# Eight-layer gated transformer kernel: the interleaving of two lanes on five engines, and the filler matmuls, chosen anew

**Trace summary.** One profiled execution on the slowest core, in us unless ns is written; L12 is line 12 of the kernel. 1 busy time (PEld: TensorE's weight loads), 2 busy tenths in 40 slices (PEclk: granted clock), 3 DMA queues, 4 the chain that ended last, 5 costly groups with the idle time before them and its releaser, 6 DMA issues.

```text
span 334.8 us, 6439 instructions; the slowest of 8 cores (324.8 to 334.8 us)
## 1 busy us (share of the span) xinstructions
PE 280.9 (84%) x2460; PEld 201.4 (60%) x2460; DVE 217.9 (65%) x717; ACT 170.3 (51%) x482; POOL 20.0 (6%) x30
## 2 busy tenths in 40 slices
PE   0679999989998899999969799789878787878676
PEld 0433445668775445577758698676746345666466
DVE  3337556699976665575964764133677877679984
ACT  1432676324235685577956785615453224434940
POOL 3000000000000000000000000000022100021000
PEclk9985599999999999999987999999979999997999
DMA  7999200000000000033874654641000000000001
GB/s 162 319 344 343 89 0 2 2 0 1 2 0 0 2 1 2 2 104 61 222 178 114 139 161 129 131 131 26 2 0 2 1 0 0 2 0 1 0 2 31
DMA packets 39693, 22.68 MB, mean 68 GB/s; under 512 B 33776, under 2 KB 37104, under 8 KB 39408
## 3 DMA queue, kind: packets, MB, share of 16 engines
q1 hardware_dynamic: 39664, 22.29, 24.6%
HBM read 16.25 MB, written 6.03 MB: 67 GB/s over the span
## 4 chain that ended last, share of the span: by engine, by line
PE 47%; DVE 27%; DMA 9%; ACT 8%; issue 4%; POOL 2%; SPq 2%; POOLq 0%; ACTq 0%; DVEq 0%
PE banks L338 5%; PE banks L402 5%; DMA w_sb<-weights 4%; PE banks L457 4%; PE banks L541 4%; PE banks L288 4%; ACT PP L814 3%; DVE nm L1157 3%; PE banks L335 2%; DMA gt<-sel_d 2%; PE banks L496 2%; PE banks L349 2%; PE banks L568 2%; DMA gt<-mix_d 1%; POOL mv L1721 1%
## 5 line engine op out<-in xcount | busy, mean ns | idle before, releaser
L814 ACT ACTIVATE PP<-banks,nm 128x128 f32<-128x128 f32 x196 | 55.1, 387 | 23.7 <-DVE nm L1157 13.7
L1157 DVE TENSOR_REDUCE nm<-banks 128x4 f32<-128x512 f32 (+1 forms) x50 | 33.0, 676 | 33.0 <-PE banks L338 29.2
L402 PE MATMUL banks<-w_sb,PP 128*128 128x128 f32 x192 | 31.4, 294 | 8.0 <-ACT PP L821 4.8
L288 PE MATMUL banks<-identb 128*128 128x256 bf16 x196 | 34.8, 285 | 2.3 <-ACT PP L972 0.9
L402 PEld LDWEIGHTS banks<-w_sb,PP 128*128 128x128 f32 x192 | 23.2, 150 | 16.1 <-ACT PP L821 6.6
L1721 POOL TENSOR_TENSOR mv<-mv,half 128x2 f32<-128x2 f32 x20 | 14.2, 709 | 271.0 <-DVE mv L1054 271.0
L288 PEld LDWEIGHTS banks<-identb 128*128 128x128 bf16 x196 | 18.4, 104 | 14.7 <-issue 8.2
L821 ACT ACTIVATE PP<-banks 128x512 f32<-128x512 f32 (+1 forms) x34 | 20.6, 616 | 6.3 <-PE banks L402 5.2
L457 PE MATMUL banks<-w_sb,qk 128*128 128x128 f32 x160 | 21.8, 277 | 0.7 <-DVE qk L1312 0.7
L457 PEld LDWEIGHTS banks<-w_sb,qk 128*128 128x128 f32 x160 | 20.0, 192 | 1.6 <-DVE qk L1312 1.2
L338 PE MATMUL banks<-qk,gs 32*128 32x512 f32 x64 | 20.9, 733 | 0.0
(11 more groups left out here) (283 smaller groups left out, 562.3 us busy)
## 6 DMA issues: line engine op xcount, KB each, us to landing
w_sb<-weights SPq DMA_DIRECT2D x1, 5599.0 KB, 32.1
w_sb<-weights SPq DMA_DIRECT2D x1, 2764.5 KB, 14.6
va<-v_d SPq DMA_DIRECT2D x4, 512.0 KB, 4.3
o_d<-oa SPq DMA_DIRECT2D x8, 256.0 KB, 3.5
va<-o_d SPq DMA_DIRECT2D x4, 512.0 KB, 4.2
pv_d<-PP SPq DMA_DIRECT2D x4, 256.0 KB, 2.9
oa<-pv_d SPq DMA_DIRECT2D x4, 256.0 KB, 3.9
v_d<-PP SPq DMA_DIRECT2D x2, 512.0 KB, 4.3
```

Source lines behind the costliest of these rows:

```text
L288: pe.matmul(bank(k, n)[:, cols(c, T)], identb[:, :], bc(identb[:, :], 1, G), start=True, stop=True, skip_group_check=True)
L402: e = pe.transpose(bank(k, 2)[:, cols(j)], P[k][:, 512 * (u % 2) + 128 * j:][:, 0:128], ident)
L814: e = act.activation(P[k][:, 512 * (u % 2) + 128 * j:][:, 0:128], bank_[:, cols(j)], ACT.Exp, bias=nm[k][:, m:m + 1])
L1157: e = dve.tensor_reduce(m, b3(scores[:, 0:maps * 128], maps), AX.X, ALU.max, negate=True)
```

**Old kernel.**

| what | us |
|---|---|
| median of 3 runs (all: 333.89, 334.48, 347.07) | 334.48 |
| span of the profiled execution, slowest core (core 5) | 334.8 |
| spans of the eight cores | 324.8 to 334.8 |
| PE busy on core 5 (matmuls, 2460) | 280.9 (84%) |
| DVE busy | 217.9 (65%) |
| ACT busy | 170.3 (51%) |
| POOL busy | 20.0 (6%) |

**Task.**

```python
# x: (32, 128, 128) fp32; each line is one layer; every layer is computed on layernorm(x)
x = x + tanh(g_xattn[0]) * L0_xattn(layernorm(x), ctx, ctx, mask, ...)   # A0: 16 heads of width 8, softmax
x = x + tanh(g_ffn[0])   * L0_ffn(layernorm(x), ...)                     # M0: 8 experts, top 2, and 2 shared
x = x + tanh(g_xattn[1]) * L1_xattn(layernorm(x), ctx, ctx, mask, ...)   # A1: as A0, with biases
x = x + tanh(g_ffn[1])   * L1_ffn(layernorm(x), ...)                     # SW: attention, value and output experts chosen per head
x = x + tanh(g_xattn[2]) * L2_xattn(layernorm(x), ctx, ctx, ...)         # ML: gated linear attention (mLSTM), 4 heads
x = x + tanh(g_ffn[2])   * L2_ffn(layernorm(x), ...)                     # CF: quantised linear, depthwise conv, silu, quantised linear
x = x + tanh(g_xattn[3]) * L3_xattn(layernorm(x), ctx, ctx, ...)         # WA: one-head attention and a feed-forward part
x = x + tanh(g_ffn[3])   * L3_ffn(layernorm(x), ...)                     # M3: 16 experts of width 64, groups, top 4, and a shared one
```

**Modification.** All five strings in `ORDERS` are replaced, so that the two lanes' pieces follow each other in another order on every engine, and with them all numbers in `SPARES`, which now add up to 308 (110 in lane 0, 198 in lane 1). Every piece, its instructions and its semaphores are the same; only their place in the streams, and the number of fillers at each place, differ. In the new PE string the last 23 digits have one 1, and the last 14 are all 0; in the old one only the last three are 0 in a row.

```diff
--- before.py
+++ after.py
@@ -40,43 +40,43 @@
 
 ORDERS = dict(
     PE=(
-        "1000001000110001011001000101010001001101101011111001010101100011010011001100101000101000000100010111"
-        "1011110101110111011101001001010011000100110101010000101110111110110100000000101000000010011110111111"
-        "1101111101010001000111000011010110001010111101101101010100101010100011111111000001100101001101011010"
-        "10111010000010111111000010111000110010101110000010000111001011111011011101111000"
+        "0101110010110011011100001010000101001000011010101111010100001101100110110011011000000000010000011110"
+        "0111110111111101010110100011100101011010010110110010011001111011010011011011001000011101011110110100"
+        "1100001001111011111000111101110011100101000010010100010101110011011000010110010011111101010101100001"
+        "10110110100001111010110000111011111111111010101000101101100000000100000000000000"
     ),
     ACT=(
-        "1000001010001101010001001101101111000101000101010100111011111100000010110011001101001000110111110100"
-        "0000000010000000001001101111011110101110111111000110111100001110010000111101111101100100001111110000"
-        "110110001001110111000001111100011001100111001000101111"
+        "0111001101010110001000011000110110101000010011101100001101111100011010011010101100100110011011101011"
+        "1001001001111010001111011011100110011000001110101111000111001011111100100000100000101101110010011001"
+        "111101010100011011100001100011110011111110000000000000"
     ),
     DVE=(
-        "0100110000011000111000110100111000100011001101000000100100001100110101101111000111110001100111001111"
-        "0011111100011000111000111000111000110000001001101000011011011000111111010101000001101100010100110110"
-        "1110011111111010000000110010001110110111001110100110001001011110001111101010110001011010000101010100"
-        "1010101011010101101011101011110010"
+        "0001111100111000100011000110100100011011001000100011101101110000011001000111100100011011001110101011"
+        "0111110011000111000111000111011010110100111110010110110010110000010111101000111001111111010110111001"
+        "1000000000110010011111111000110110011000001111101011001001110001000101000001011101011111111111011100"
+        "1101111000000001000000010000010000"
     ),
     POOL=(
-        "0101010101001101010011"
+        "0101011010110101011000"
     ),
     SP=(
-        "00000000010111011101110001001100011111111001"
+        "110100111001010101101010111111001000000010"
     ),
 )
 
 
 SPARES = (
     (
-        0, 0, 4, 4, 12, 1, 0, 0, 1, 0, 0, 0, 3, 0, 0, 0, 0, 0, 0, 0, 0, 0, 2, 0, 0, 0, 1, 0, 0, 0,
-        0, 0, 0, 0, 0, 0, 0, 0, 2, 0, 1, 0, 0, 0, 0, 4, 0, 0, 2, 0, 4, 1, 0, 1, 0, 0, 4, 0, 0, 0,
-        0, 0, 0, 1, 1, 0, 4, 0, 0, 0, 0, 0, 0, 4, 4, 4, 0, 3, 2, 3, 0, 4, 0, 8, 2, 0, 0, 0, 0, 0,
-        0, 2, 0, 0, 1, 0, 0, 4, 3,
+        6, 12, 1, 8, 3, 0, 0, 0, 4, 0, 2, 0, 0, 0, 0, 0, 0, 0, 0, 0, 1, 0, 2, 0, 0, 4, 0, 0, 1, 0,
+        4, 0, 0, 0, 0, 0, 0, 0, 4, 1, 0, 0, 0, 0, 0, 0, 4, 0, 0, 0, 0, 0, 0, 3, 0, 0, 0, 0, 0, 0,
+        0, 0, 0, 0, 0, 0, 0, 0, 0, 0, 0, 0, 4, 0, 0, 0, 12, 0, 0, 0, 0, 12, 0, 0, 2, 0, 8, 0, 0, 0,
+        0, 0, 5, 0, 0, 0, 0, 0, 0, 7, 0,
     ),
     (
-        0, 2, 0, 0, 3, 0, 0, 1, 0, 0, 2, 0, 3, 1, 0, 4, 4, 0, 2, 2, 1, 0, 0, 0, 0, 0, 1, 1, 0, 1,
-        0, 0, 0, 0, 0, 0, 0, 2, 2, 0, 0, 0, 0, 3, 0, 0, 2, 0, 0, 2, 2, 0, 0, 1, 1, 0, 0, 0, 0, 1,
-        0, 2, 1, 4, 0, 0, 0, 0, 0, 0, 4, 4, 0, 0, 8, 1, 6, 0, 8, 0, 2, 0, 4, 0, 1, 0, 2, 0, 2, 0,
-        0, 0, 6,
+        11, 3, 3, 0, 12, 1, 2, 1, 0, 0, 7, 0, 0, 0, 0, 1, 0, 0, 8, 5, 2, 1, 4, 11, 0, 0, 2, 0, 1, 0,
+        1, 0, 0, 0, 0, 0, 0, 0, 0, 0, 0, 0, 0, 0, 0, 1, 6, 1, 10, 6, 0, 0, 8, 0, 0, 0, 0, 1, 0, 4,
+        0, 0, 0, 0, 0, 0, 0, 5, 0, 0, 0, 0, 0, 0, 0, 0, 0, 0, 0, 0, 0, 10, 0, 0, 12, 0, 0, 2, 12, 3,
+        0, 0, 0, 11, 5, 0, 0, 12, 0, 11, 2,
     ),
 )
 
```

**Effect.** Run time went up by 2.7%.

The kernel with the change takes 345.88 us (median; 341.50 to 368.69), beside 334.65 us for the kernel before. The ratio is 1.0266, with a 95% interval of 1.0162 to 1.037: slower, by 9 us of 334.65; whether by more than 2% the interval leaves open. Each kernel also has slow executions, with a lower clock on the cores of a die or a time over 1.5% above its fastest one, which the medians keep and the ratios leave out; where only one fast execution is left, its time is given in place of the median. The profiled execution took 343.49 us; its slowest core is core 0.

What follows compares the result with a forecast made beforehand. No engine was taken as full; how well the two lanes cover each other's waits, and the granted clock, set the time. 334.5 + 3 (fillers) - 4 (clock) - 3 (orders) = 330.5 us, range 320 to 340 us.

Steps and rivals of the forecast that it cites:

- The clock term: Core 5's half-clock stretch from 25 to 42 us: busier PE ahead of it gives back clock, 4 us gained.
- The count of fillers: 112 fillers added; the new numbers' early ones make PE busier ahead of the 25 to 42 us stretch; no separate size.
- The filler cost: 112 added fillers, 12.2 us if all on the path; most fall into PE's 54 us of waits, 3 us paid.
- The forecast's strongest way to the other side: Pieces ahead of their inputs hold both lanes, filler groups stand on the chain: 334.5 + 12 - 4 = 342.5 us.
- The orders: Interleaving of the two lanes over all layers: some 3 us gained from the new orders, with a wide spread.
- the forecast's shorter end: At the end, lane 1 finishes first and lane 0 alone: shorter last weighed sum, lane 0's waits uncovered; no separate size.

**Why the prediction was wrong.**

The prediction was 330.5 us, 320 to 340, with a small gain as its middle (3 us on the path for 112 more fillers, 4 us back from the clock, 3 us from the orders); the change took 345.88 us beside 334.65, a ratio of 1.0266. Clock deficit means (1 - granted clock) x time. A0, M0, A1, SW, ML, CF, WA and M3 are the eight layers in order; each lane of two batch elements runs through all of them.

**The main cause.** The new order of the lanes leaves PE without work for 2.15 us at about 211 to 217 us, behind lane 1's last matmuls of the layer SW: DVE does lane 1's residual and the start of its layer norm ahead of the division that lane 0's next matmuls wait for. No filler stands between 194 and 235 us. After that wait TensorE's granted clock falls from 2.4 to 1.2 GHz, for 10 to 24 us on six of the eight cores and for some 3 us on a seventh. There the same block of eight matmuls (L541) takes 1.85 us in place of 1.16. The stretch between the two lanes' ends of SW then takes 25.9 us on average, and 20.3 us where the clock holds, so 5.6 us of the 7.0 us by which the mean span rose (330.0 to 337.0) come from this one dip. With 18 fillers in that wait and nothing else changed, the stretch took 20.3 us on all eight cores and the kernel's ratio to before fell from 1.0266 to 1.0028. The Trainium skill, TensorE: Matmul & The Clock Gate, section "HAM oscillation — how this bites in real kernels", tells of a kernel whose waits bring the clock down, so that what follows runs cold. The traces here agree with that on seven cores; core 4, whose clock held over the same wait, shows that one such wait does not always do it.

**The clock term, -4 us: wrong sign, and the step that failed.** The forecast took core 5's stretch from 25 to 42 us, at half clock, as something that more early fillers would mend, and gave 4 us for it. That dip was core 5's alone: the other seven cores of the kernel before had a clock of 1.00 there, and the next slowest core ended 3.6 us before core 5, so no more than that could be won from it in this execution. The dips common to the cores were not looked at: near 240 and 298 us on all eight, near 207 us on six, near 170 us on five. Nor is it shown that early fillers mend core 5's dip: with the new fillers in the old orders PE was busy for 6.32 us from 8 to 16 us in place of 4.65, and core 5 was at half clock from 23 to 40 us again. With the change the early fillers did fill PE (7.07 us of the same 8), yet A0's deficit rose from 1.0 to 2.4 us, as five of eight cores now dipped from about 40 us on, behind a new 2.54 us wait of PE for DVE. Over the whole kernel the clock deficit, (1 - granted clock) x time, rose from 9.0 to 15.8 us on average, and from core to core the disputed stretch shows 0.8 us lost for 1 us of deficit: some 5 us more, where 4 us less was forecast.

**The count of fillers.** The forecast took more fillers as more cover for the clock. The total does not tell: the stretch that mattered had none, where the kernel before had five groups of four between 212 and 221 us. The new orders with the 196 old fillers ran at a mean clock of 0.935 and took 347.42 us; the old orders with the 308 new ones took 355.57 us. Neither set did as well in the other's order.

**The filler cost, +3 us: not refuted.** Where the clock held, the layers M0 and A1 took 34.8 and 37.3 us with the change's 47 fillers and 34.1 and 36.7 us with none: 1.3 us for 5.1 us of fillers. At that share 112 fillers would cost 3 us, an estimate from these two layers alone. The 18 put into the 2.15 us wait cost nothing. The chain of waits gives the fillers' line a larger share after (the page has 6%, 4% before):

```profile
PE 58%; DVE 20%; ACT 10%; DMA 7%; issue 3%; SPq 1%; POOL 0%; ACTq 0%
PE banks L402 7%; PE banks L288 6%; PE banks L338 5%; PE banks L457 4%; DMA mix_d<-gs 3%; PE banks L541 3%; PE banks L674 3%; ACT PP L814 3%; PE banks L568 3%; PE banks L349 3%; PE banks L335 2%; DVE nm L1157 2%; PE banks L511 2%; DMA ctxT<-ctxT 2%; ACT PP L821 1%
```

Six per cent would be 20 us, but without any filler the kernel was not faster (cores 4 and 5 took 351.7 and 354.6 us, beside 332.4 and 332.1): the chain also runs through fillers that stand where PE would otherwise wait. The forecast's strongest way to the other side, 342.5 us, came near the result by the wrong mechanism: it kept the clock gain and charged 12 us of fillers. Where fillers were put to places chosen for another order they did cost: 3.3 us in ML and CF for the old numbers of SW and ML in the new order.

**The orders, -3 us: not seen.** With the dip filled, the kernel with the new orders and fillers has a mean span of 331.4 us at a deficit of 8.5 us, against 330.0 us at 9.0 us before: 1.4 us more, where the forecast's filler and order terms add up to nothing. The runs do not part the two terms. M3 is shorter by 8.3 us and A1 by 7.0, as the forecast's shorter end suggested, but SW and WA give it back.

**What stays open.** Why the clock fell for long on six cores, briefly on one and not at all on another over the same 2.15 us wait; why it lasted so long on the six, when in the kernel before waits of 2.5 to 3.4 us near 205 and 293 us were followed by dips of only 3 to 7 us; what brings about the dip near 165 us, which 24 more fillers ahead of it did not remove; what filling the 2.54 us wait in A0 would give; and the remaining 1.4 us of the mean span.

**What to carry to other kernels.**

Before pricing a clock dip, look at the granted clock of every core over time: a dip that one core has cannot be priced as the kernel's, and one that most cores have is to be looked for in the order of the instructions. When streams are woven anew, look for new waits of PE that no filler covers, try fillers right there, and measure: 18 of them in a 2.15 us wait won back 2.4% here, while 24 more ahead of a second wait changed nothing. Their number in all does not tell.

**What the runs showed of the hardware that was not expected.**

- A single 2.15 us wait was followed by a clock of 1.2 GHz for 10 to 24 us on six cores; core 1's PE is shown busy for 22.23 of the 27 us around it (mean clock 0.68).
- In the kernel before, near 205 us, six cores wait 2.5 to 3.4 us and their clock falls for 3 or 7 us; core 5 waits 2.22 us and core 1 has no wait over 1.5 us there, and their clock stays.
- One program in one execution behaves differently from core to core: 20.3, 21.6, 24.6, 27.6 and 30.2 us for the same stretch, with the clock held on the first and lowest on the last.
- From core to core of the change, the span rises by about 1 us for 1 us of deficit: core 5 at 0.964 takes 332.1 us and core 0 at 0.939 takes 341.7 us, 9.6 us more for 8.9 us of deficit.
- Matmuls on 64-row tiles (L568 x32, 1.98 us) and on narrow tiles (L555 x64, 1.13 us) slowed down with the clock like full ones, to 3.68 and 1.93 us.
